# A transformer layer on eight cores: another prologue, other blocks between the maxima, another order in the tail

## What was changed

The warm-up has 12 products instead of 14. The first projection takes the high parts of x for both feature tiles before any low part, and GpSimd builds `minus_ident` only when the low parts of x are there. Between the maxima of units 0 and 1, the other work stands in 5 blocks instead of 8 (9 with the turning of unit 0's maxima, which followed one of the 8), and that turning now stands inside one of the 5. In the tail, the first half of gate (0, 0) stands ahead of the last attention product, the order of the events is another, the banks of gate and up are others, and the last two pairs of the second half's down projection are summed tile by tile.

```diff
-WARM = 14
+WARM = 12
-FFN_BEFORE = {(0, 2): (0, 0), (1, 0): (0, 1), (1, 1): (0, 2)}
+FFN_BEFORE = {(0, 2): (0, 0), (1, 1): (0, 2)}
 AFTER = {
     1: [("project", 1, 1), ("project", 2, 0)],
-    3: [("low", 1), ("project", 2, 1)],
-    5: [("project", 3, 0)],
-    7: [("select", 0), ("select", 1)],
-    9: [("low", 2), ("select", 2)],
-    11: [("select", 3)],
-    13: [("project", 3, 1)],
-    15: [("low", 3), ("values", 0)],
+    4: [("low", 1), ("project", 2, 1), ("project", 3, 0)],
+    7: [("low", 2), ("select", 0), ("select", 1)],
+    10: [("select", 2), ("select", 3), ("turn_max", 0), ("project", 3, 1)],
+    13: [("low", 3), ("values", 0)],
 }
 TAIL = [
-    ("tanh", 0, 0), ("turn_o", 5), ("divide", 5), ("pg", 0, 0), ("hf", 0, 0), ("gate", 0, 1), ("turn_att", 1, 1),
-    ("split_att", 1, 1), ("hh", 0, 0), ("hl", 0, 0),
-    ("gate", 0, 2), ("out_proj", 1, 1), ("stats", 1), ("tanh", 0, 1),
-    ("up", 0, 1), ("pg", 0, 1), ("tanh", 0, 2), ("up", 0, 2), ("down", 0, 0), ("apply", 1), ("turn_x1", 1), ("hf", 0, 1),
...
-    ("down", 0, 1), ("hh", 1, 1), ("down", 0, 2), ("hf", 1, 2), ("hl", 1, 1), ("hh", 1, 2), ("down", 1, 0), ("hl", 1, 2),
-    ("stats", 2), ("down", 1, 1), ("down", 1, 2), ("stats_tile", 0), ("stats_tile", 1), ("apply", 2),
+    ("gate", 0, 0), ("tanh", 0, 0), ("turn_o", 5), ("divide", 5), ("up", 0, 0), ("pg", 0, 0), ("turn_att", 1, 1),
+    ("split_att", 1, 1), ("gate", 0, 1), ("hf", 0, 0), ("out_proj", 1, 1), ("tanh", 0, 1), ("hh", 0, 0), ("hl", 0, 0),
+    ("stats", 1), ("up", 0, 1), ("pg", 0, 1), ("gate", 0, 2), ("tanh", 0, 2), ("up", 0, 2), ("down", 0, 0), ("apply", 1),
+    ("turn_x1", 1), ("hf", 0, 1), ("split_x1", 1), ("hh", 0, 1), ("hl", 0, 1), ("pg", 0, 2), ("gate", 1, 0), ("tanh", 1, 0),
...
+    ("hl", 1, 1), ("up", 1, 2), ("pg", 1, 2), ("hf", 1, 2), ("down", 0, 1), ("down", 0, 2), ("hh", 1, 2), ("down", 1, 0),
+    ("hl", 1, 2), ("stats", 2), ("last_down", 0), ("last_down", 1), ("stats_tile", 0), ("stats_tile", 1), ("apply", 2),
     ("apply_tile", 0), ("apply_tile", 1),
 ]
...
-        if s == STEPS:
-            order += [("gate", 0, 0), ("up", 0, 0)]
+        if s == STEPS - 1:
+            order.append(("gate_first", 0, 0))
...
-        if s and s % STEPS_U == 0 and s <= RM_STEPS:
+        if s > STEPS_U and s % STEPS_U == 0 and s <= RM_STEPS:
             order.append(("turn_max", s // STEPS_U - 1))
...
         def ffn_banks(half, k):
-            banks = ((fi_ps, rm_ps, fi_ps), (rm_ps, fi_ps, sc_ps))[half][k]
-            return banks[:, 0, :], banks[:, 1, :]
+            fi = fi_ps[:, 0, :], fi_ps[:, 1, :]
+            return ((fi, (sc_ps[:, 0, :], pv_ps[:, :]), fi),
+                    ((sc_ps[:, 0, :], rm_ps[:, 1, :]), fi, (rm_ps[:, 0, :], sc_ps[:, 1, :])))[half][k]
...
+            pool.wait_ge(xl_done, CT)
             nc.gpsimd.tensor_tensor(minus_ident[:, :], zeros[:, 0:P], ident[:, :], ALU.subtract).then_inc(minus_done, 1)
...
+            first_terms = [(wqkh, xh, 0), (wqkl, xh, 0), (wqkh, xh, 1), (wqkl, xh, 1), (wqkh, xl, 0), (wqkh, xl, 1)]
...
-            for c in range(CT):
-                project(0, c)
+            for i, (w, x, c) in enumerate(first_terms):
+                pe.wait_ge(xh_done[c], 1) if x is xh else pe.wait_ge(xl_done, c + 1)
+                if c == 0:
+                    pe.wait_ge(wqkh_done, 1) if w is wqkh else pe.wait_ge(wqkl_pool_done, 1)
+                last = mm(part_bank(0), w[:, 0, c, :], x[:, c, :], start=(i == 0), stop=(i == len(first_terms) - 1))
+            last.then_inc(part_full, 1)
...
                     if (half, k) == (0, 1):
-                        pe.wait_ge(att_done, len(PLACES))
-                        if which:
-                            pe.wait_ge(res_done, HT * HALVES)
+                        pe.wait_ge(ot_done, UNITS) if which else pe.wait_ge(exp_done, 2 * RM_STEPS)
+                    elif (half, k) == (1, 0):
+                        pe.wait_ge(res_done, HT * HALVES) if which else pe.wait_ge(pg_done, nth("pg", 0, 1))
...
+                    if event[0] == "down":
+                        half, pairs, ts = event[1], (event[2],), range(HT)
+                    else:
+                        half, pairs, ts = 1, range(1, PAIRS), (event[1],)
```

More of the change, by code:

```diff
@@ L351, in turned_x1 @@
         def turned_x1(half, c):
-            return (fi_ps if half == 0 else sc_ps)[:, c, 0:TH]
+            if half == 0:
+                return fi_ps[:, c, 0:TH]
+            return (rm_ps[:, 0, 0:TH], sc_ps[:, 1, 0:TH])[c]
         def ffn_banks(half, k):
-            banks = ((fi_ps, rm_ps, fi_ps), (rm_ps, fi_ps, sc_ps))[half][k]
-            return banks[:, 0, :], banks[:, 1, :]
+            fi = fi_ps[:, 0, :], fi_ps[:, 1, :]
+            return ((fi, (sc_ps[:, 0, :], pv_ps[:, :]), fi),
+                    ((sc_ps[:, 0, :], rm_ps[:, 1, :]), fi, (rm_ps[:, 0, :], sc_ps[:, 1, :])))[half][k]
         def ffn_slot(buffer, half, k):
@@ L759, in _ @@
             terms = [(wqkh, xh), (wqkh, xl), (wqkl, xh)]
+            first_terms = [(wqkh, xh, 0), (wqkl, xh, 0), (wqkh, xh, 1), (wqkl, xh, 1), (wqkh, xl, 0), (wqkh, xl, 1)]
             def project(n, c):
                 for i, (w, x) in enumerate(terms):
-                    if n == 0:
-                        pe.wait_ge(xh_done[c], 1) if x is xh else pe.wait_ge(xl_done, c + 1)
                     if w is wqkh:
@@ L769, in project @@
                     else:
-                        pe.wait_ge(wqkl_pool_done, 1 if n == 0 else 2)
+                        pe.wait_ge(wqkl_pool_done, 2)
                     last = mm(part_bank(n), w[:, n, c, :], x[:, c, :], start=(c == 0 and i == 0),
@@ L963, in _ @@
                                 last.then_inc(x1_turned, 1)
-                elif event[0] in ("gate", "up"):
+                elif event[0] in ("gate", "up", "gate_first"):
                     half, k = event[1:]
-                    which = ("gate", "up").index(event[0])
+                    which = int(event[0] == "up")
+                    pieces = {("gate_first", 0): (0,), ("gate", 0): (1,)}.get((event[0], PAIRS * half + k), (0, 1))
                     if half == 0 and k == 0:
@@ L977, in _ @@
                         pe.wait_ge(free, nth(user, *FFN_BEFORE[half, k]))
-                    for i in range(2):
+                    for i in pieces:
                         g = 2 * k + i
@@ L985, in _ @@
                                       part[:, half, c, :], start=(q == 0), stop=(q == len(steps) - 1))
[L986 to L990, removed]
+                    if 1 in pieces:
+                        last.then_inc((gate_full, up_full)[which], 1)
+                elif event[0] in ("down", "last_down"):
+                    if event[0] == "down":
+                        half, pairs, ts = event[1], (event[2],), range(HT)
+                    else:
+                        half, pairs, ts = 1, range(1, PAIRS), (event[1],)
+                    if event == ("down", 1, 0):
+                        pe.wait_ge(hf_done, nth("hf", 0, 1))
@@ L991, in _ @@
                         pe.wait_ge(pg_done, nth("pg", 1, 1))
-                    if k == 0 and half == 0:
+                    if event == ("down", 0, 0):
                         pe.wait_ge(exp_done, 2 * RM_STEPS)
[L994 to L1005, removed]
+                    for k in pairs:
+                        for part in (hh, hl):
+                            if part is hh:
+                                pe.wait_ge(hh_done, nth("hh", half, k))
+                            else:
+                                pe.wait_ge(hl_done, nth("hl", half, k))
+                            for t in ts:
+                                for g in (2 * k, 2 * k + 1):
+                                    last = mm(down_tile(half, t), part[:, half, g, t * P:(t + 1) * P], wdT[:, g, :],
+                                              start=(g == 0 and part is hh and (t == 0 or half == 1)),
+                                              stop=(g == NH - 1 and part is hl and (t == HT - 1 or half == 1)), skip_group_check=True)
+                                if k == PAIRS - 1 and part is hl:
+                                    last.then_inc(down_full, 1)
```

## The program it belongs to

```python
# attention: 16 heads of 16
q, k, v = (x @ W.T for W in (Wq, Wk, Wv))              # split into heads
s = einsum('bhtd,bhsd->bhts', q, k) / sqrt(16)
m = max(s, axis=-1); e = exp(s - m)
out = einsum('bhts,bhsd->bhtd', e, v) / (sum(e, axis=-1) + 1e-8)
x = layernorm(x + out @ Wo.T + bo)
# feed-forward: 256 -> 768 -> 256, weights are integers times 1/127
h = silu(x @ wg.T) * (x @ wu.T)
x = layernorm(x + h @ wd.T)
```

## Where the time went without the edit

| what | value |
|---|---|
| time, median of 3 runs | 107.3 us (106.56 to 109.92) |
| the profiled execution: time, and span on the slowest core | 107.25 us, 105.5 us (the cores: 103.4 to 105.5) |
| TensorE busy | 93.6 us (89%) |
| VectorE busy | 70.0 us (66%) |
| ScalarE busy | 60.7 us (58%) |
| GpSimd busy | 39.0 us (37%) |
| TensorE busy in 80 to 90 us / 90 to 100 / 100 to 105.5 | 8.06 / 9.69 / 0.00 us |
| the chain that ended last, by engine | PE 66%, DVE 10%, DMA 6%, POOL 6%, issue 4%, ACT 4% |

### One profiled run, no edit

One profiled execution on the slowest core, in us unless ns is written; L12 is line 12 of the kernel. 1 busy time (PEld: TensorE's weight loads), 2 busy tenths in 40 slices (PEclk: granted clock), 3 DMA queues, 4 the chain that ended last, 5 costly groups with the idle time before them and its releaser, 6 DMA issues.

```text
span 105.5 us, 2038 instructions; the slowest of 8 cores (103.4 to 105.5 us)
## 1 busy us (share of the span) xinstructions
PE 93.6 (89%) x745; PEld 59.5 (56%) x745; DVE 70.0 (66%) x139; ACT 60.7 (58%) x121; POOL 39.0 (37%) x77
## 2 busy tenths in 40 slices
PE   5968999999999999999999998999987798999800
PEld 2315555555765555545464553656566696999700
DVE  5116578888459898989979871456106477875690
ACT  4014654564678989798978769379740704554000
POOL 2639535109970030242414016030000431738660
PEclk9999999999999999999999999999999999999985
DMA  0899860414765006060807100000000000000005
GB/s 10 140 328 268 216 181 6 96 30 70 180 138 114 0 9 155 3 149 3 154 7 129 23 6 0 3 0 0 6 0 0 0 0 0 6 0 0 0 3 196
DMA packets 5801, 6.94 MB, mean 66 GB/s; under 512 B 896, under 2 KB 4416, under 8 KB 5792
## 3 DMA queue, kind: packets, MB, share of 16 engines
q0 software_dynamic: 3200, 3.15, 14.0%
q1 hardware_dynamic: 2160, 3.15, 11.1%
q10 hardware_dynamic: 432, 0.52, 2.2%
HBM read 4.59 MB, written 0.52 MB: 48 GB/s over the span
## 4 chain that ended last, share of the span: by engine, by line
PE 66%; DVE 10%; DMA 6%; POOL 6%; issue 4%; ACT 4%; POOLq 1%
PE pv_ps L905 12%; PE rm_ps L849 9%; DMA x_in<-xT 6%; PE fi_ps L984 6%; PE rm_ps L984 5%; PE sc_ps L888 4%; PE sc_ps L771 4%; POOL qk L381 3%; PE rm_ps L1001 3%; ACT e L574 2%; PE rm_ps L922 2%; PE fi_ps L813 2%; PE sc_ps L984 2%; PE fi_ps L950 2%; PE fi_ps L849 2%
## 5 line engine op out<-in xcount | busy, mean ns | idle before, releaser
L649 DVE TENSOR_REDUCE negmax<-rm_ps 128x1 f32<-128x512 f32 x55 | 35.4, 685 | 5.6 <-PE rm_ps L849 5.4
L574 ACT ACTIVATE e<-sc_ps 128x512 f32<-128x512 f32 x43 | 24.3, 592 | 5.7 <-PE sc_ps L888 3.2
L905 PE MATMUL pv_ps<-e,v 128*32 128x256 f32 x256 | 20.4, 391 | 0.6 <-ACT e L574 0.4
L849 PE MATMUL rm_ps<-qk 48*128 48x512 f32 x55 | 19.5, 460 | 0.0
L888 PE MATMUL sc_ps<-qk 50*128 50x256 f32 x86 | 17.6, 313 | 0.0
L519 POOL TENSOR_TENSOR hl<-wvo_in,hh 128x512 fp32r<-128x512 f32 x6 | 7.8, 1294 | 17.6 <-ACT hh L526 17.5
L849 PEld LDWEIGHTS rm_ps<-qk 48*128 48x128 f32 x55 | 8.8, 183 | 8.5 <-issue 5.2
L888 PEld LDWEIGHTS sc_ps<-qk 50*128 50x128 f32 x86 | 12.0, 185 | 1.2 <-issue 0.7
L574 ACT ACTIVATE e<-fi_ps 128x512 f32<-128x512 f32 x16 | 9.5, 593 | 2.3 <-PE fi_ps L888 2.0
L905 PEld LDWEIGHTS pv_ps<-e,v 128*32 128x32 f32 x256 | 5.0, 108 | 5.6 <-ACT e L574 1.4
L888 PE MATMUL fi_ps<-qk 50*128 50x256 f32 x32 | 7.2, 303 | 0.0
(11 more groups left out here) (184 smaller groups left out, 193.8 us busy)
## 6 DMA issues: line engine op xcount, KB each, us to landing
qk<-parts SPq DMA_DIRECT2D x13, 64.0 KB, 2.4
wgT<-wg POOLq DMA_DIRECT2D x2, 384.0 KB, 5.6
wuT<-wu POOLq DMA_DIRECT2D x2, 384.0 KB, 3.9
wdT<-wd POOLq DMA_DIRECT2D x2, 384.0 KB, 4.3
qk<-parts POOLq DMA_DIRECT2D x11, 64.0 KB, 3.2
wvo_in<-wvo SPq DMA_DIRECT2D x2, 256.0 KB, 7.3
xb<-x_tok SPq DMA_DIRECT2D x1, 512.0 KB, 9.7
wqk_in<-wqk SPq DMA_DIRECT2D x2, 128.0 KB, 6.2
```

The source lines that it names most:

```text
L574: nc.scalar.activation(flat(e[:, a % RING, 2 * b:2 * b + 2, :]), score_bank(2 * a + b), ACT.Exp, scale=DH ** -0.5).then_inc(exp_done, 1)
L649: nc.vector.tensor_reduce(negmax[:, u % 2, t, j:j + 1], rm_bank(event), AX.X, ALU.max, negate=True).then_inc(rm_free, 1)
L849: mm(rm_bank(event), qs[rows_of(group, KQ), slot, t * P:(t + 1) * P], ks[rows_of(group, KQ), slot, :], start=True, stop=True).then_inc(rm_ ...
L905: last = mm(pv_ps[VC * j:VC * (j + 1), 0:TH], v1[:, kt, 4 * quad + j, :], e[:, a % RING, j, :], start=(kt == 0), stop=(kt == TT - 1), tile ...
```

## Timing with the edit

The edit saved 4.1% of the run time.

The changed kernel takes 102.98 us (median of 4 runs, 102.54 to 105.82), against 107.84 us for the kernel before, measured beside it (4 runs, 106.56 to 109.92). The ratio is 0.9591, with a 95% interval of 0.9478 to 0.9705: 4.4 us less, with 3.2 to 5.6 us in the interval. All ratios leave out slow runs: those in which one die was over 1% longer than the other at a lower granted clock, as in the run of 105.82 us, and those over 1.5% above the fastest of the same kernel. The profiled execution took 103.38 us, with a span of 101.6 us on the slowest core (the cores: 99.1 to 101.6).

A forecast was written before the change was run, and what follows sets the result against it. TensorE was taken to bound the kernel in both places, the start and the tail. The terms 2.0 + 1.0 + 0.3 + 0.4 = 3.7 us off 107.3 led to a predicted 103.7 us, range 102.4 to 106.0.

The forecast's parts named there:

- Waits of TensorE in the tail: Last quarter: waits of 0.36, 0.72 and 0.94 us filled with work that is there anyway, 2.0 us, all on the path.
- The end: Last projection: tiles finished one after the other, so tile 1's residual no longer starts 1.1 us behind the last product; about 1.0 us.
- The first projection: Start: the new order of the projections no longer waits for the first low part, worth 0.3 us.
- The blocks: Between the maxima: three blocks fewer at 0.2 us per change of shape make 0.6, counted as 0.4 us.
- The way to slower: Projections and first maxima: shorter warm-up leaves TensorE at half pace, 4.6 us more, time 108.2 us; chance of slower 0.04.

## Looking back

### Why the prediction was right

I predicted 103.7 us (102.4 to 106.0) from the sum of four terms: 2.0 us of waits in the tail, 1.0 us behind the last product, 0.3 us in the first projection and 0.4 us from the blocks between the maxima (their sum, 3.7 us off 107.3, gives 103.6). The time was 102.98 us, the ratio 0.959. The main cause is the tail: with the new tail alone on the old kernel the ratio was 0.969, with the new start alone 0.9935. That the sum came out so near is in part luck: 0.3 us too much at the end stand against some 0.4 us too little in the other three terms.

*Waits of TensorE in the tail: 2.0 us predicted, 2.2 us measured.* This is the largest part, and its mechanism was right. The sizes of its parts were not, and they cancel. TensorE executes in program order, and behind the attention it has some 20 us of products left; the other engines keep up. A wait in that order is therefore paid in full; that is shown for the longest one, and for the other two it is read from the traces of before and after. The change put work that was there anyway into the three waits, 0.36 us for the last exponentials, 0.72 us for the divided attention and 0.94 us for the residual, and gave the up product another bank. With the wait for the residual put back alone, order and banks left as they are, the stretch from the last attention product to the split of x1 grew from 8.62 to 9.81 us. The Trainium skill's page "Perfetto Trace Analysis" (Optimization Strategies) has the general goal: keep the matmul engine as busy as possible, and where it idles for other engines, optimize those that block the critical path. Here the order was changed and not the other engines. The traces agree with the goal: TensorE was busy for 9.54 of the ten microseconds from 76 to 86 us, 7.98 before.

The parts of the term differ from what I took. A wait cost more than its length: eight products right behind one take 1.19 us, and 0.96 us elsewhere, so two of the waits cost 0.23 us more each. And the half gate product ahead of the last attention product brought less than the 0.36 us that it was to fill: its four products take 0.67 us there, where half of a block of eight would be 0.48, and the last attention product started only 0.66 us sooner than before, where it had been 0.90 us ahead. In sum: 2.02 us of waits and twice 0.23 us, less 0.24 us, is 2.2 us. Of these, 1.0 us come ahead of the output projection and 1.2 us behind it, where the wait for the residual stood.

*The end, 1.0 us predicted, 0.7 us measured: this term was mis-sized.* I said that tile 1's residual started 1.1 us behind the last product. That was the distance from tile 0's residual, which starts before tile 1's last product is done (it ended at 99.70 us, tile 1's residual started at 100.60: 0.9 us). Of this 0.2 us are left, the time that VectorE still needs for tile 0. With only the old order of the last sums put back into the changed kernel, the stretch from the split of x1 to the last normalised tile took 14.63 us, as before, instead of 13.92.

*The first projection, 0.3 us predicted, 0.37 us measured.* High parts first, no wait for a low part (0.34 us before): as forecast. Counted from the start of the first projection it is 0.45 us, as the input came 0.08 us later in the profile after. Only the whole start was run alone; its two terms are told apart by the traces.

*The blocks, 0.4 us predicted, 0.5 us measured.* 0.62 us were won at the first tile of unit 2 and 0.51 us kept at the first attention product. The pace that I read (0.2 us for each change of shape, three blocks fewer) gave 0.6 us, and I took a third off since the first scores were to wait for the transfer of unit 0's maxima. That step was wrong, and it is luck that the figure came near: after the change ScalarE copies those maxima 0.4 us later (22.11 us, 21.72 before), and yet the first scores start 0.74 us sooner (25.27 us, 26.01 before). What holds the start back now is VectorE, which TensorE waited 0.17 us for at unit 2. I also left out GpSimd, which before the change had the maxima of unit 1 ready only at 28.38 us, when TensorE came to turn them; now it has them at 27.14 us, ahead of TensorE.

*The way to slower* that I named was TensorE at half its pace after a shorter warm-up, 4.6 us over 23 products. The half clock exists: in some executions, on single cores whose input came late, the projections ran at a granted clock of 0.50 to 0.57, and the first maximum came 5.9 to 6.9 us after the first projection, where it took 4.9 on the changed kernel's core with late input. So where it was found it cost 1.0 to 2.0 us at the start, not 4.6: the full pace was back by the first maximum. But it was not found in the profile of the changed kernel, and a warm-up of 14 products did not prevent it on a core that had waited 1.81 us. With 8 products five cores of eight had not yet reached the full pace at their first projection, and still kernels with 8, 12 and 14 products cannot be told apart by their times (0.969, 0.959 and 0.965 of the kernel before, each by more than 1% either way). It did not set the time here.

### What to carry to other kernels

Where one engine executes in order and its work fills the stage, count its waits in that stage: each one that can be covered by work from further down the order is worth about its length (0.94 us of wait cost 1.19 us here), and whether a bank or the order makes the wait is seen by putting the wait back alone. At the very end, finish the output piece by piece rather than all pieces together, and measure what stands behind the last instruction from that instruction's end, not from the first step that follows it. Gains on an engine that stays the bottleneck, at the start and at the end, added up here: 3.1% and 0.65% alone, 4.1% together, within the intervals.

### What the runs showed of the hardware

- TensorE loses time at each change: the first product of 512 columns after a wait or another shape is 0.33 to 0.34 us ahead of the next, the following ones 0.23 to 0.24 us, and eight products of 256 columns take 1.19 us behind a wait and 0.96 us in a stream.
- TensorE's clock fell on cores that had stood idle for 1.81, 1.99, 2.33, 2.49, 2.56 and 2.86 us between a warm-up of 8 to 14 products and the first projection: granted clock 0.50 to 0.57 in the stretch from 9 to 12 us, the 1.2 GHz level, and back at the full clock by the attention stage. On all cores that had waited 1.65 us or less the granted clock stayed at 1.00. The Trainium skill's page "TensorE: Matmul & The Clock Gate" (What's actually happening) describes the same two levels, half as the state after idling and full after activity; the products' spacing of 0.43 and 0.23 us on one core of the kernel with the new start alone agrees.
- A granted clock of 1.00 in the record does not show that TensorE is at its full pace. With a warm-up of 8 products, five cores of eight had their projections 0.42 to 0.43 us apart with a granted clock of 1.00, where 0.23 to 0.24 us is the full pace.
- VectorE's copy of 512 columns into the high part took 0.43 us where GpSimd ran no instruction on two tensors when it began. Where GpSimd's subtraction for `wqkl` was running, the copy ended 0.28 to 0.29 us behind it: it took 0.44 us on the core of the page before, 0.64 us on that of the page after, and up to 1.00 us on other cores. VectorE's subtraction for the low part took 0.68 to 0.69 us where GpSimd ran none when it began, and ended 0.54 to 0.56 us behind a subtraction for `wqkl` or `minus_ident` that was running: it took 0.80 us next to the building of `minus_ident` on the core of the page before, and 1.10 us next to `wqkl` on others. The Trainium skill's page "Advanced Engine Details and Errata" (GPSIMD Details) says that GpSimd shares a read and a write interface with VectorE, and that VectorE's instructions with two inputs in SBUF, or in a two-port mode, conflict with it; the durations of the subtraction agree, and no trace shows in which mode the copy ran.
